# Attention and spectral filter in one kernel: weight splits and loads of v placed differently

**Profile.** The page is one execution under the profiler, slowest core; times in us unless marked ns, Lnnn a source line. Parts: engine busy times, 40 slices in busy tenths (PEclk is TensorE's granted clock), DMA queues, the critical chain, the costliest instruction groups (busy, mean ns, idle before and its releaser), DMA issues.

```text
span 635.4 us, 8823 instructions; the slowest of 8 cores (627.8 to 636.3 us)
## 1 busy us (share of the span) xinstructions
PE 604.8 (95%) x3179; PEld 500.5 (79%) x3179; DVE 443.9 (70%) x646; ACT 385.0 (61%) x634; POOL 133.2 (21%) x141
## 2 busy tenths in 40 slices
PE   5999999999989999999999999999989888899996
PEld 4889999787877777776777777777768687899985
DVE  4854323544257888887888888875777779786775
ACT  2554321323358998887889898899701245855761
POOL 3100000000030033112213202020546049324015
PEclk8899999999999999999999999999999898899999
DMA  8277989573365684486386367100160071032002
GB/s 233 71 227 227 260 180 246 186 215 114 121 171 146 148 176 125 86 179 144 65 190 161 71 145 163 40 17 18 47 213 27 1 205 30 16 104 86 1 2 99
DMA packets 62018, 78.74 MB, mean 124 GB/s; under 512 B 10100, under 2 KB 44788, under 8 KB 61848
## 3 DMA queue, kind: packets, MB, share of 16 engines
q1 hardware_dynamic: 60104, 72.76, 43.5%
q0 software_dynamic: 1872, 5.43, 3.3%
HBM read 51.83 MB, written 26.29 MB: 123 GB/s over the span
## 4 chain that ended last, share of the span: by engine, by line
PE 78%; DVE 8%; ACT 5%; issue 3%; POOL 2%; DMA 2%; POOLq 0%; SPq 0%; ACTq 0%; DVEq 0%
PE a_ps L589 14%; PE a_ps L592 8%; PE a_ps_m L191 6%; PE a_ps L237 6%; PE a_ps L722 6%; PE a_ps L721 6%; PE a_ps L720 6%; PE a_ps L238 6%; PE f_ps_b L1260 4%; PE f_ps_i L1279 4%; PE f_ps_f L1224 3%; PE f_ps_a L1242 3%; PE p_ps L1059 2%; POOL p_wl L973 2%; ACT x L248 1%
## 5 line engine op out<-in xcount | busy, mean ns | idle before, releaser
L225 DVE TENSOR_REDUCE a_mx<-a_ps_m 128x1 fp32r<-128x1024 f32 x96 | 117.1, 1220 | 34.4 <-PE a_ps_m L191 34.1
L265 DVE TENSOR_TENSOR a_pl<-x,xt 128x1024 fp32r<-128x1024 f32 x96 | 117.4, 1223 | 16.2 <-ACT xt L256 16.1
L248 ACT ACTIVATE x<-a_ps 128x1024 f32<-128x1024 f32 x96 | 97.9, 1020 | 28.8 <-PE a_ps L238 24.6
L256 ACT ACTIVATE xt<-x 128x1024 fp32r<-128x1024 f32 x96 | 101.7, 1059 | 2.8
L589 PE MATMUL a_ps<-vd,xt 128*128 128x512 f32 x288 | 87.3, 391 | 0.0
L237 PE MATMUL a_ps<-a_q,a_k 128*128 128x512 f32 x192 | 76.4, 398 | 3.2 <-ACT x L248 1.6
L720 PE MATMUL a_ps<-xt,vd 128*128 128x512 f32 x192 | 75.4, 393 | 0.5 <-ACT x L283 0.5
L722 PE MATMUL a_ps<-a_pl,vd 128*128 128x512 f32 x192 | 75.7, 394 | 0.0
L721 PE MATMUL a_ps<-xt,vd 128*64 128x512 f32 x192 | 75.5, 393 | 0.0
L238 PE MATMUL a_ps<-a_q,a_k 128*128 128x512 f32 x192 | 75.3, 392 | 0.0
L589 PEld LDWEIGHTS a_ps<-vd,xt 128*128 128x128 f32 x288 | 53.9, 188 | 11.8 <-issue 0.3
(11 more groups left out here) (170 smaller groups left out, 1062.9 us busy)
## 6 DMA issues: line engine op xcount, KB each, us to landing
qk_scr<-x SPq DMA_DIRECT2D x24, 512.0 KB, 3.6
a_q<-qk_scr SPq DMA_DIRECT2D x36, 256.0 KB, 6.6
a_k<-qk_scr SPq DMA_DIRECT2D x36, 256.0 KB, 7.6
wp<-in_L_conv_w_qkv SPq DMA_DIRECT2D x8, 768.0 KB, 7.8
v_scr<-x SPq DMA_DIRECT2D x24, 256.0 KB, 5.3
vd<-v_scr SPq DMA_DIRECT2D x12, 512.0 KB, 9.3
w_scr<-xt POOLq DMA_DIRECT2D x8, 509.2 KB, 6.8
rb<-rec_scr SPq DMA_DIRECT2D x12, 256.0 KB, 3.9
```

Source lines behind the costliest of these rows:

```text
L225: dve.reduce_max(att.mx[:, r, c:c + 1], att.ps_m[:, :], axis=AX.X).then_inc(att.max_read, 1)
L248: act.activation(att.prob[:, s % RP, :], att.ps_s[:, s % RS, :], ACT.Exp, scale=1 / math.sqrt(D)).then_inc(att.exp_done, 1)
L256: act.activation(att.ph[:, s % RP, :], att.prob[:, s % RP, :], ACT.Copy).then_inc(att.hi_done, 1)
L265: dve.tensor_tensor(att.pl[:, w, :], att.prob[:, w, :], f(att.ph[:, w, :]), ALU.subtract).then_inc(att.lo_done, 1)
```

**Timings so far.**

- median of 3 runs: 639.42 us
- profiled execution, its own time: 638.07 us
- its span, slowest core (core 6): 636.3 us, clock 0.980
- TensorE busy: 604.8 us (95%)
- VectorE busy: 443.9 us (70%)
- ScalarE busy: 385.0 us (61%)
- GpSimd busy: 133.2 us (21%)

**Computes.**

```python
# layer 0: 12 heads of 64
t = _gn(x).reshape(B, C, N).transpose(0, 2, 1)
qkv = t @ w_qkv + b_qkv                       # 768 -> 3*768
attn = softmax(q @ k.T * 64**-0.5)            # per head, 1024 x 1024
x = x + (attn @ v) @ w_proj + b_proj          # back to [B, C, 32, 32]
# layer 1: spectral filter
xf = rfft2(_gn(x))
xf = complex_mul(xf, w1) + b1                 # 8 blocks of 96 channels
xf = xf * (sqrt(xr*xr + xi*xi + 1e-8) > 0.01)
xf = complex_mul(xf, w2) + b2
x = x + irfft2(xf)
```

**Change tried.** In the projections, the six tiles of the next chunk's weights are split two at a time behind the first three items of a chunk, no longer all behind the second. The loads of v for heads 2 and 3 (r = 1, 2) are issued after the wait for all stores of the first stage, no longer after its last matmul. In heads 2 to 9, ScalarE's part of the filter weights' split is done at step 0 of the head, no longer at step 5.

```diff
--- before.py
+++ after.py
@@ -406,9 +406,6 @@
                 else:
                     sp.dma_start(v_scr[part * VH:(part + 1) * VH, :, a, :].rearrange("g p e -> p g e"),
                                  f(ob[:, r, 0:2 * CW]).rearrange("p (g e) -> p g e", g=VH)).then_inc(stored[r], 16)
-            sp.wait_ge(mm_done, ITEMS)
-            for r in range(1, HB):
-                v_load(sp, att, v_scr, r, r)
 
         @block.gpsimd
         def _(pool):
@@ -431,11 +428,11 @@
             def split_weight(ci, t):
                 act.activation(wh[:, 1 - ci % 2, t, :], wst[:, ci % 2, t, :], ACT.Copy, scale=rstd[:, t:t + 1]).then_inc(wh_done, 1)
 
-            def split_weights(ci):
+            def split_weights(ci, ts=range(CT)):
                 act.wait_ge(w_loaded[ci % 2], 16 * ((ci + 1) // 2))
                 if ci >= 2:
                     act.wait_ge(mm_done, starts[ci - 1])
-                for t in range(CT):
+                for t in ts:
                     split_weight(ci, t)
 
             def split_first(t):
@@ -480,8 +477,8 @@
                 else:
                     dst = ob[:, r, 0:2 * CW].rearrange("p (g k e) -> p g k e", g=VH, k=2)[:, :, 1, :]
                     act.activation(dst, ps[:, s % BANKS, 0:CW].rearrange("p (g e) -> p g e", g=VH), ACT.Copy).then_inc(hi_done, 1)
-                if s == starts[ci] + 1 and 1 <= ci < len(CHUNKS) - 1:
-                    split_weights(ci + 1)
+                if s - starts[ci] < QT and 1 <= ci < len(CHUNKS) - 1:
+                    split_weights(ci + 1, range(2 * (s - starts[ci]), 2 * (s - starts[ci]) + 2))
                 if s == TURN_AT:
                     shift_rows(act, att, 0)
                 if s + 1 in SCORES_AT:
@@ -652,7 +649,7 @@
 
     TURN = 2
     LEAD_S = 3
-    SIDE = 5
+    SIDE = 0
     with ExitStack() as ctx:
         sb = lambda n, s, d=F32: ctx.enter_context(nc.sbuf_tensor(n, s, d))
         k1, k2, q1, q2, mx, ps_m = att.k1, att.k2, att.q1, att.q2, att.mx, att.ps_m
@@ -673,6 +670,8 @@
         def _(sp):
             for q in att.stored:
                 sp.wait_ge(q, STORED)
+            for r in range(1, HB):
+                v_load(sp, att, v_scr, r, r)
             shift_load(sp, att, 1)
             sp.dma_start(wp[:, :, :], w_proj.rearrange("(t p) n -> p t n", p=P)).then_inc(att.wp_loaded, 16)
             for dst, src in ((att.bp, b_proj), (att.bv, b_v)):
```

**After the run.** The kernel needs nearly the same time, 0.49% less.

The kernel after the change takes 636.91 us (median; 635.38 us at best) beside 640.18 us before, 20 runs each. The ratio is 0.9951 (95% interval 0.9934 to 0.9968): 0.0049 x 640.18 = 3.1 us faster, where 2.8 us were forecast.

A forecast was written before the change was run, and what follows sets the result against it. TensorE was taken to bound the kernel before and after, so only its few waits could be won. Terms -1.9 - 1.3 - 0.4 + 0.8 = -2.8 us took 639.4 to 636.6 us, range 634.0 to 639.5 us.

The forecast's parts named there:

- the catching up: After TensorE's first wait, behind the last store of k: about 0.4 us more should go.
- the first term: Projections: splitting two weight tiles per item removes TensorE's two waits for a row maximum, -1.3 us together.
- the second far too large: Loads of v put after the last stores of k: -1.9 us, and -0.4 us in the catching up.
- the third came out of a price and a gain: Filter split at step 0: wins nothing, costs 0.1 us in each of eight heads, +0.8 us.
- The loads of v: -1.9 us forecast: Third exponential's wait for the last store of k: moving the loads removes TensorE's whole 1.9 us behind it.
- near 3 us, which takes the whole 1.9 us away: Last store of k, 5.6 us to land, expected near 3 us without the loads of v behind it.
- The filter split wins nothing: TensorE doesn't wait for it at step 5: In the heads, moving ScalarE's filter split from step 5 to step 0 was to gain nothing.
- The price of step 0: Turn of each head: low part and maximum get later, charged 0.1 us in each of eight heads, 0.8 us.
- The chain was named rightly: Before each head's turn, the low part and the maximum get later too, charged 0.1 us per head.
- 0.8 us of slack: At step 0, between the exponential delayed by five filter operations and the scores needing it: 0.8 us stays.
- The rival: No slack at turns: TensorE takes 1.07 us eight times, 8.6 us, ending near 644.4 us; no separate chance given.

**Why the prediction was right, and where it was wrong.**

The main cause of the gain is the weights' split over three items. Done alone it took the kernel from 640.55 to 637.87 us (ratio 0.9957, 0.9927 to 0.9987), and it shortens the projections by 1.8 us on each core, 146.0 to 144.2. All six splits (2.45 us on VectorE) had stood ahead of a row maximum that TensorE waited for, twice; with two at a time (0.87 us) there is room. The prediction named this, but sized it at 1.3 us by the list of waits. TensorE lost 0.9 us each time, as the list counts only the idle time past the modelled end of a matmul.

The prediction added up to -2.8 us, and the measured change is -3.1. That the number fits so well is partly luck. The forecast had -1.3 us for the weight splits, -2.3 for the loads of v with the catching up behind them, and +0.8 for the filter split. The mean span of the eight cores moved by -2.2, -0.6 and +0.4 us with each part alone, and by -2.5 with the whole change: the first term was too small, the second far too large, and the third came out of a price and a gain that were both larger than forecast, so the errors cancelled.

- **The loads of v: -1.9 us forecast, nothing measurable alone.** The prediction had the last store of k slowed by the two loads of v issued right behind it; with them moved the store was to land "near 3 us, which takes the whole 1.9 us away". That step failed, in its size. The 1.9 us were read from one core, the slowest; over the eight cores TensorE's wait was 0 to 1.9 us, 0.95 us in the mean, and the loads' move alone left 0.2 us. That is 0.6 us in the mean span and a ratio of 0.9992 (0.9962 to 1.0022). With the whole change the store did land in 2.7 to 3.0 us on six cores, but took 4.5 and 4.6 us on two, where ScalarE stood 3.1 and 3.2 us and TensorE 0.8 and 0.9. On these two TensorE's next wait, the 0.4 us of catching up, stayed as well. (It is also the fourth exponential, not the third, that waits for the store.) The Trainium skill, "DMA: Bandwidth & Descriptors", section "Two DMAs through the same engine are not ordered", says that descriptors of one queue start in order but are pipelined, with reads and writes queued separately. The trace agrees as far as it goes: the store was issued ahead of the loads and landed after 3.4 to 5.6 us with them behind it, 2.7 to 4.6 with them moved.

- **"The filter split wins nothing: TensorE doesn't wait for it at step 5": wrong.** TensorE doesn't wait for ScalarE's operations there, but for what GpSimd does next. Its 509 KB store ran into the loads of a later head; SyncE stood up to 9.0 us for the store of the softmax sums behind them, the load of the row maxima was issued late, and one head took up to 24.35 us instead of 22.4 (27.2 on one core with the weight splits alone, where TensorE waited for a load of k as well). The profile before did hold a wait of TensorE there, 1.1 us on the slowest core, put down to "issue"; the prediction left it out. Moved to step 0 the split clears this on nearly every core: the same head takes 22.8 us on all eight in the profiles of the change and of this part alone, and on seven of eight when the whole change was run again (23.35 us on the eighth). With the other two parts of the change kept, ScalarE's split left at step 5 and GpSimd's store held back instead, the head took 22.4 us on five of eight cores and 23.4 to 23.8 on three, and the mean span fell by 4.0 us against before (five runs), more than with the whole change (2.5). Why three cores kept a long head stays open, and so does how much of the effect belongs to the loads of filter weights that GpSimd issues right behind its store, as they moved with it. The Trainium skill, "DMA: Bandwidth & Descriptors", section "Issuing engines are not separate DMA queues", says that DMAs of ScalarE, SyncE and GpSimd run on the same 16 engines and interleave. The trace agrees: six loads took mostly 12 to 14.6 us with GpSimd's store among them and 10.2 to 12.2 us without.

- **The price of step 0: 0.1 us per head forecast, 0.2 to 0.4 measured.** Eight heads pay 2.3 us together, 22.6 to 22.8 us instead of 22.4. The chain was named rightly (VectorE late with the low part and the maximum), and the scores kept their 0.8 us of slack; what was missed is that, besides the turn, the row maximum of a neighbouring step is late too.

Price and gain of the filter move nearly balance in the mean (alone +0.4 us in the mean span). Whether the slowest core gains by it isn't shown: the move alone gave 0.998 (0.9955 to 1.0004). What the profiles do show is that a wait that fell differently on each core became a price that all pay alike: the nine heads from the second turn to the last take 224.6 to 226.2 us on the eight cores before and 226.5 to 226.8 after. The spread between the slowest and the fastest core is 6.6 to 7.0 us with the split at step 0 and 8.0 to 8.8 us with it at step 5, but most of it comes from parts that the change doesn't touch: before, the cores take 32.2 to 37.0 us up to the first eviction of the projections, and 214.3 to 217.8 us from the last turn to the end. The rival, TensorE taking the whole 1.07 us at each turn, didn't come; about a third of it did.

**What to carry to other kernels.**

Read a wait on all cores before it is put into a sum: the one that hung on a store was 0 to 1.9 us here, by core, and the kernel's time is the slowest core's. A piece of side work costs where its engine stands and also where the DMA that it releases lands, so follow its releases as far as the next load that someone needs. And a wait that the profile puts down to nothing ("issue") is worth its own look: here it was a chain of DMAs: the loads that GpSimd's store met, the small store behind them, and the load that waited for it.

**What was not expected of the hardware.**

A 4 KB store, issued behind six loads of 256 KB and one of 512 KB, kept SyncE from its next issue for 7.9 to 9.1 us on the eight cores before, at the place of the long head, and for 6.9 to 8.2 us after. In the last heads, where no such loads go ahead, the same store was waited for 1.0 to 1.1 us: a small transfer that others wait for paid for the large ones ahead of it.

And the projections, where no wait of TensorE hung on a DMA, took the same time to 0.1 us on all eight cores before (146.0 us), where the granted clock was 1.00, while the cores' spans differed by 8.5 us. When the whole change was run again, two cores whose clock was 0.98 there took 147.0 us instead of 144.2.
